# Columns of ones on TensorE between the work of two edge loops of a graph network

### What does this kernel compute?

```python
# layers 0 and 1: edge rows summed by node (both ends in layer 0, the second end in layer 1)
edge_aggr = zeros.at[row].add(edge_attr).at[col].add(edge_attr)
agg = segment_sum(edge_attr, col, num_segments=N)
# layer 3: one message per edge, summed by its target node
m_in = concatenate([x[row], x[col], edge_attr], axis=-1)
h = relu(m_in @ msg_w1 + msg_b1)
messages = h @ msg_w2 + msg_b2
summed = segment_sum(messages, col, num_segments=N)
```

### What was edited?

TensorE gets matmuls of bf16 ones, each of 512 columns, whose results nobody reads. In the scatter stage three go ahead of every pair, and sixteen in place of three ahead of every 32nd pair; they write a PSUM bank that nothing else uses, and wait for nothing. In the last edge pass sixteen go ahead of the loop and four ahead of each pair's transposes, behind the waits that those have; they write the bank that the transposes then overwrite. `sum_block_messages` is not touched.

```diff
--- before.py
+++ after.py
@@ -74,6 +74,10 @@
 ROWB = 4
 HOTB = 4
 WINB = 8
+WARM_UP = 16
+WARM_SLOT = 4
+WARM_PAIR = 3
+WARM_EVERY = 32
 
 
 class Signal:
@@ -339,6 +343,12 @@
         tail_zero = signal("tail_zero")
         idx_read = signal("idx_read")
 
+        def stream_ones(pe, bank, times):
+
+            for _ in range(times):
+                pe.matmul(acc[:, bank * BANK:(bank + 1) * BANK].rearrange("p (a n) -> p a n", n=P), ones_b[:, :],
+                          ones_b[:, :].rearrange("p (a n) -> p a n", a=1).broadcast_to([P, BANK // P, P]), start=True, stop=True)
+
         def bank_pair(i):
             return acc[:, BANK * i:BANK * i + BANK]
 
@@ -668,6 +678,7 @@
                 return i % PRING * 2 * BANK
 
             R_AT = PRING * 2 * BANK
+            IDLE_BANK = 2 * PRING + 1
             RANKS = KC * NK
 
             def row_group(g):
@@ -842,6 +853,7 @@
                     rank(0)
                     for i in range(PAIRS):
                         g, q, c = i // PG, i // PG % ROWG, i % PG * 2
+                        stream_ones(pe, IDLE_BANK, WARM_UP if i % WARM_EVERY == 0 else WARM_PAIR)
                         if c == 0 and g + 1 < GROUPS:
                             rank(g + 1)
                         pe.wait_ge(hots_made.h, hots_made.at(i + 1))
@@ -1816,6 +1828,7 @@
                             if not is_first(it, i - 2):
 
                                 pe.wait_ge(turn_out.h, turn_out.at(i - 1) + it * RING)
+                            stream_ones(pe, T_AT // BANK + i % 2, WARM_SLOT)
                         o = T_AT + i % 2 * BANK + j * P
                         last = pe.transpose(acc[:, o:o + P], rows[:, i, j, :], ident[:, :])
                         if j == G - 1:
@@ -1845,6 +1858,7 @@
                         last = pe.matmul(acc[:, o:o + P], turned[:, i % MR, j * P:(j + 1) * P], w_msg[:, 2, :], start=False, stop=True)
                         if j == G - 1:
                             last.then_inc(made.h, 1)
+                    stream_ones(pe, T_AT // BANK, WARM_UP)
                     steps_of(pe, (turn_rows, 0), (total, 8), (product, 2), parts=[{"j": j} for j in range(G)])
             for s in (turn, turn_out, made, plus, cut, summed, wins_ready, collected):
                 s.passed(PAIRS)
```

### What does the profiler show before the change?

One profiled execution on the slowest core, in us unless ns is written; L12 is line 12 of the kernel. 1 busy time (PEld: TensorE's weight loads), 2 busy tenths in 40 slices (PEclk: granted clock), 3 DMA queues, 4 the chain that ended last, 5 costly groups with the idle time before them and its releaser, 6 DMA issues. The chain is left out here.

```text
span 1980.8 us, 29826 instructions
## 1 busy us (share of the span) xinstructions
PE 1411.2 (71%) x8157; PEld 1176.9 (59%) x8158; DVE 826.3 (42%) x2558; ACT 541.2 (27%) x1393; POOL 803.8 (41%) x844
## 2 busy tenths in 40 slices
PE   4777677777777769676769652667777676777689
PEld 3566565565556568643669431566666665666673
DVE  4566566566566556435331330222333222223230
ACT  6343343343333377011000030121212211212121
POOL 3566566565565500000000006555555555555500
PEclk9999999999999999968689665555555555555557
DMA  6222222222222168560000023334334333333411
GB/s 203 79 86 87 75 86 86 75 86 84 78 85 81 48 191 241 166 68 1 1 1 2 1 69 104 92 101 109 106 103 109 109 104 99 105 104 108 115 37 32
DMA packets 194193, 174.24 MB, mean 88 GB/s; under 512 B 45051, under 2 KB 166771, under 8 KB 193939
## 3 DMA queue, kind: packets, MB, share of 16 engines
q1 hardware_dynamic: 167444, 117.97, 21.4%
q0 software_dynamic: 26624, 54.79, 9.7%
HBM read 134.52 MB, written 38.15 MB: 87 GB/s over the span
## 5 line engine op out<-in xcount | busy, mean ns | idle before, releaser
L1749 POOL DMA_INDIRECT between<-p_table,src_g x416 | 396.8, 954 | 784.8 <-issue 608.2
L707 POOL DMA_INDIRECT rows_by_block<-h_t,mean_bc x312 | 301.1, 965 | 214.4 <-issue 117.4
L855 PE MATMUL acc<-n_nm 128*128 128x384 bf16 (+1 forms) x832 | 247.6, 453 | 170.6 <-DVE n_nm L759 115.5
L1820 PE MATMUL acc<-ident,between 128*128 128x128 f32 x416 | 179.1, 431 | 247.9 <-DMA between<-q_table 118.2
L1845 PE MATMUL acc<-w_msg,between 128*128 128x128 f32 x832 | 308.3, 474 | 0.0
L1820 PEld LDWEIGHTS acc<-ident,between 128*128 128x128 f32 x416 | 90.6, 218 | 273.1 <-issue 152.2
L855 PEld LDWEIGHTS acc<-n_nm 128*128 128x128 bf16 x832 | 96.0, 134 | 250.9 <-issue 130.1
L1801 ACT ACTIVATE between<-acc 128x256 f32<-128x256 f32 x208 | 79.6, 383 | 593.0 <-remote 265.3
L1831 PEld LDWEIGHTS acc<-between 128*128 128x128 f32 x832 | 222.8, 330 | 12.7 <-issue 10.6
L1845 PEld LDWEIGHTS acc<-w_msg,between 128*128 128x128 f32 x832 | 215.2, 318 | 0.7
L1831 PE MATMUL acc<-between 128*128 128x24 f32 x832 | 198.1, 328 | 6.0 <-issue 3.7
(11 more groups left out here) (182 smaller groups left out, 2072.8 us busy)
## 6 DMA issues: line engine op xcount, KB each, us to landing
h_t<-rows_by_block SPq DMA_DIRECT2D x73, 387.0 KB, 3.8
between<-in_edge_attr SPq DMA_DIRECT2D x207, 128.0 KB
h_t<-in_edge_attr SPq DMA_DIRECT2D x78, 256.0 KB
between<-in_dst SPq DMA_DIRECT2D x51, 288.0 KB
between<-p_table,src_g POOLq DMA_INDIRECT x416
agg_sum<-in_edge_attr SPq DMA_DIRECT2D x25, 256.0 KB
rows_by_block<-h_t,mean_bc POOLq DMA_INDIRECT x312
rows_by_block<-x_nm SPq DMA_DIRECT2D x1, 4644.0 KB, 15.9
```

What stands on the lines that cost most here:

```text
L707: pool.indirect_dma_start(rows_by_block, bass.IndirectOffsetOnAxis(ap=place_in_table[:, t:t + 1], axis=0), row_group(g)[:, j, :], None).th ...
L855: pe.matmul(acc[:, to:to + (b1 - b0) * WS].rearrange("p (b w) -> p b w", w=WS)[:, :, 0:W], low_hot[:, h + j, :], wide_hot[:, h + j, b0 * W ...
L1749: pool.indirect_dma_start(got[:, q, j * D:(j + 1) * D], None, p_table, bass.IndirectOffsetOnAxis(ap=src_g[:, n * G + j:n * G + j + 1], axi ...
L1820: last = pe.transpose(acc[:, o:o + P], rows[:, i, j, :], ident[:, :])
```

### How long did it take before?

| stretch of the span (us) | stage | PE busy (us) | DVE busy (us) | POOL busy (us) | granted clock |
|---|---|---|---|---|---|
| 160 to 320 | scatter | 119.45 | 95.27 | 96.79 | 1.00 |
| 480 to 640 | scatter | 119.51 | 95.04 | 93.83 | 1.00 |
| 1200 to 1400 | last edge pass | 118.80 | 47.47 | 118.92 | 0.50 |
| 1400 to 1600 | last edge pass | 142.44 | 57.83 | 113.39 | 0.50 |
| 1600 to 1800 | last edge pass | 139.82 | 57.74 | 112.95 | 0.50 |

### Did it help?

Slower: a run takes 2.0% more time than it did.

The kernel with the change took 2,026.18 us (median of 9 runs, 2,007.14 to 2,032.06) against 1,984.49 us (median of 10): a ratio of 1.0205, 95% interval 1.0176 to 1.0234. It is slower; the interval leaves open whether by less or more than 2%. The profiled execution's span went from 1,980.8 to 2,025.7 us.

What follows compares the result with a forecast made beforehand. GpSimd was taken to set a floor of some 2.6 us per pair under both stages, with TensorE slow at 1.2 GHz above it. Scatter -73 us and last pass -62 us sum to -135 us: 1,850 us, between 1,745 and 1,975.

Steps and rivals of the forecast that it cites:

- TensorE ran both stages at 1.2 GHz: Scatter stage and last edge pass: TensorE taken to run at 1.2 GHz in both, though the scatter profile shows 1.00.
- the streams lift the clock: Both stages: if the added streams lift the clock, TensorE's own 2.4 us per pair about halves.
- TensorE's time per pair: Both stages: own 2.4 us about halves, streams add 0.69 us (scatter) and 0.92 us (last pass).
- The price at 2.4 GHz: Both stages: one stream of 512 columns costs 0.23 us at the fast clock, scaled from 192 columns at 0.086 us.
- TensorE's speed sets the pace of the last pass: Last pass: TensorE's 2.36 us become 1.18 + 0.92, counted as 0.3 us per pair, -62 us.
- GpSimd's floor: Both stages: 955 ns per gather and about 0.33 us of issue make some 2.6 us per pair.
- The waits ahead of the transposes: Last pass: TensorE's waits before the transposes, 110.6 us, are mostly for loads and stay.
- the gain in the scatter stage: Scatter stage: half of the saved 1.2 us is streamed away, leaving 0.35 us per pair, -73 us.
- the wait of VectorE for the rank matmul: Scatter stage: this 81.0 us wait, with TensorE's 82.5 us for one-hots, puts TensorE's latency in the loop.
- The way to the other side: Last pass: clock stays low, four streams make TensorE 4.3 us per pair, about +200 us, 2,110 us; chance of slower 0.21.

### Why was the prediction wrong?

The prediction was 1,850 us, a gain of some 135 us; the kernel took 2,026.18 us against 1,984.49 us. Below, a standstill is a stretch in which TensorE's results reach ScalarE and VectorE only several us after its matmuls, and GpSimd's gaps are its idle times over 0.6 us between two of its DMA issues.

**Right: TensorE ran both stages at 1.2 GHz, and the streams lift the clock.** Although the profile showed 1.00 for the scatter stage, a weight load took 333 ns in both stages before and 192 ns after, and the mean granted clock after was 0.81 in the scatter stage and 0.85 in the last pass.

**Wrong, and the main cause of the loss: TensorE's time per pair.** The prediction had the streams take 0.69 us per pair in the scatter stage and 0.92 us in the last pass, at 0.23 us each, and let the rest of TensorE's 2.4 us about halve, so that a pair would need some 1.9 and 2.1 us of it. Measured, TensorE's busy time per pair rose, from 2.42 to 2.65 us in the scatter stage and from 2.37 to 2.47 us in the pass (busy share times the time of a pair). From the first stream of a set to the start of the next matmul, the streams took 147.0 us over 140.5 pairs and 123.0 us over 117.5 pairs, 1.05 us per pair in both, which leaves 1.60 and 1.42 us for the rest. The price at 2.4 GHz was right: the matmul behind four streams started 0.86 us after the first of them (median of 86 sets). What failed is that TensorE would stand at that level all the time: of the 118 sets in those 400 us of the pass 20 ran at 1.2 GHz, where four streams took 1.68 us, and behind 28 of the 52 standstills of the pass TensorE started again at 1.2 GHz. The bursts of 16 were left out of the sum as well, which makes 3.4 streams per pair in the scatter stage and not 3.

In the scatter stage a pair went from 3.22 to 3.42 us, with TensorE 0.23 us more busy and 0.03 us less idle: the stage grew by as much as TensorE's added time. With as many streamed matmuls of 4 columns the kernel took 1,985.45 us, a ratio of 0.9995 to before, against 2,026.18 us with 512: the loss comes with the columns, and not with the number of instructions. The 4-column streams did not lift the clock (0.765 over the span, as before), so that run does not part the columns from the clock that they raise. In the pass TensorE's busy time does not tell the length: with 4 columns it was 2.56 us per pair, and the pass took 719.3 us against 723.2 before. With the streams in the pass alone the kernel lost 0.37%; how they cost the pass that much stays open.

**Wrong: that TensorE's speed sets the pace of the last pass.** The prediction named GpSimd's floor of some 2.6 us per pair and then counted 0.3 us per pair from TensorE as if it added to the waits (-62 us; the pass measured +6). It does not: in 37 of 49 standstills before the change, and 40 of 52 after it, TensorE's results came through 1.0 to 2.1 us after GpSimd had ended a run of gathers, mostly six to eight, and TensorE's idle time per pair hardly moved (0.99 and 0.93 us). With half of the gathers left out the pass fell from 723 to 482 us, with TensorE at 1.2 GHz and busy for all of a stretch of 200 us. The waits ahead of the transposes, taken for late loads, went with it. The Trainium skill, "Perfetto Trace Analysis", section "DMA Instruction — SWDGE (GPSIMD)", says that the profile ends such an instruction when its descriptors are generated and not when the data has moved; the trace agrees in that each takes 0.95 us whether DMA engines move 105 or 130 GB/s. Even with those gathers left out, the streams brought nothing (1,755.0 us with them, 1,747.0 without).

**Wrong: the gain in the scatter stage.** The prediction read the wait of VectorE for the rank matmul (81.0 us) as time that a faster TensorE gives back, and counted -73 us; the stage grew by 36.6 us, and that wait by 9.5 us to 90.5. With the streams put behind the rank matmul instead of ahead of it the stage was as long (708.9 us), so their place is not the reason; with 4 columns it was back at 675.7 us. Between standstills, at 2.4 GHz, the stage ran faster than before: from the first wide matmul of one group of two pairs to that of the next, the 48 groups wholly at that level took 4.90 us in the median, where before the 51 groups with under 1 us of TensorE's idle time took 5.63. Over all groups the mean rose from 6.49 to 6.81 us. Behind the one standstill that was looked at, TensorE had no idle time left at 1.2 GHz; GpSimd's gaps grew by 34.0 us in the stage. That the slow restart feeds those gaps fits the waits, and was not tried by itself.

**The way to the other side** was put as a clock that stays low in the last pass, at 2,110 us. The clock rose there, and the loss came mostly from the scatter stage: with the streams in that stage alone the kernel took 2,017.11 us, with them in the pass alone 1,994.77 us.

### What carries over to other kernels?

Streams that keep TensorE's clock up are work on TensorE: count part of them at the slow price, because the clock can fall in a pause (it had behind 28 of the 52 standstills of the pass here), and that is when the next result is wanted. Before pricing a faster engine, sum up what the pacing engine does by itself (here GpSimd, 501 to 505 us in each of the two stages, before and after) and ask whether the faster engine shortens its gaps; if they stay, nothing is gained. A granted clock of 1.00 is only as good as the records behind it: compare the durations of one shape in two stages.

### What did the runs show of the hardware?

While GpSimd issued gathers back to back, TensorE's results reached ScalarE and VectorE up to 9 us late (past the first six pairs of the pass), and came through mostly (37 of 49 before the change, 40 of 52 after it) 1.0 to 2.1 us after GpSimd's last gather of the run. With a single gather per pair one wait of 3.0 us of this kind was left in 300 us; with the streams beside single gathers there were 12, 35.6 us in all and 3.1 us at most. Neither engine waits for GpSimd by the program at these places.

The signals themselves came late. In the trace after the change, TensorE raises one semaphore with the second transpose of a pair; for the transposes that started at 1611.11 and 1613.14 us the rises are recorded at 1619.58 and 1619.80 us, together with that of a product which started at 1609.56 us (1619.68), while a rise of ScalarE's semaphore in between is recorded at the very end of its instruction (1610.09). The ends of matmuls in a profile are modelled, so whether TensorE or only its signals stood still is not told, and what held them back no run here shows.

The standstills did not go by the number of TensorE's instructions in a way that costs time: with 4-column streams ScalarE's waits of this kind at 1400 to 1800 us rose from 140.1 to 204.9 us, and the pass took 719.3 us against 723.2. With half of the gathers and no streams TensorE was busy for 200 of 200 us at a granted clock of 0.50, and with the streams for 183 of 200 us at 1.00.
